# An expert stage written out over its 16 groups, with indirect transfers that take their index columns from the row table

## The edit

The index tiles, the copies into them and the semaphores around them go; the indirect transfers take their index columns from the row table. The stage's loops over groups are written out for all 16 groups on every engine, so that group numbers and waited-for counts are constants. GpSimd's scatter waits for a free `out` slot by a constant count from group 2 on, where it did so from group 4 on.

```diff
-        idx_in, idx_out = ([sb(f"{n}{i}", [P, GC], I32) for i in range(SLOTS_G)] for n in ("idx_in", "idx_out"))
...
         def groups(eng, one):
-            for g in range(SLOTS_G):
-                one(g, g, 0)
-            with eng.Fori(1, NG // SLOTS_G - 1) as i:
-                for s in range(SLOTS_G):
-                    one(SLOTS_G * i + s, s, i)
-            for g in range(NG - SLOTS_G, NG):
+            for g in range(NG):
                 one(g, g % SLOTS_G, g // SLOTS_G)
...
-            with sp.Fori(0, NG // 2 - 1) as i:
-                for s in range(2):
-                    sp.wait_ge(down_psum, GE * (2 * i + s + 1))
-                    load_group(sp, io, 2 * i + s + 2, W1[s], W2[s], loaded[s])
+            for g in range(2, NG):
+                sp.wait_ge(down_psum, GE * (g - 1))
+                load_group(sp, io, g, W1[g % 2], W2[g % 2], loaded[g % 2])
...
-            def indices(dst, g, which, count):
-                pool.tensor_copy(dst[:], tab[:, bass.ds(g, 1), which].rearrange("p g c -> p (g c)")
-                                 ).then_inc(idx_ready, 1)
-                pool.wait_ge(idx_ready, count + 1)
-                pool.sem_inc(pool_passes, 1)
-            def gather(g, s, k, count):
-                if not isinstance(g, int) or g >= SLOTS_G:
+            def gather(g):
+                s = g % SLOTS_G
+                if g >= SLOTS_G:
                     pool.wait_ge(in_psum, g - SLOTS_G + 1)
                     pool.wait_ge(weighed, g - SLOTS_G + 1)
-                indices(idx_in[s], g, 0, count)
                 for c in range(GC):
                     pool.indirect_dma_start(G[s][:, c, :], None, rows,
-                                            bass.IndirectOffsetOnAxis(ap=idx_in[s][:, c:c + 1], axis=0)
+                                            bass.IndirectOffsetOnAxis(ap=tab[:, g, 0, c:c + 1], axis=0)
                                             ).then_inc(gathered[s], 16)
-            def scatter(g, s, k, count):
-                if not isinstance(g, int) or g >= SLOTS_G:
-                    pool.wait_ge(scattered[s % 2], 16 * GC * (2 * k + s // 2 - 1))
-                indices(idx_out[s], g, 1, count)
+            def scatter(g):
+                if g > 1:
+                    pool.wait_ge(scattered[g % 2], 16 * GC * (g // 2))
                 pool.wait_ge(out_ready, g + 1)
-                pool.sem_inc(pool_passes, 1)
                 for c in range(GC):
-                    pool.indirect_dma_start(results, bass.IndirectOffsetOnAxis(ap=idx_out[s][:, c:c + 1], axis=0),
-                                            out[s % 2][:, c, :], None, bounds_check=NZ - 1, oob_is_err=False
-                                            ).then_inc(scattered[s % 2], 16)
+                    pool.indirect_dma_start(results, bass.IndirectOffsetOnAxis(ap=tab[:, g, 1, c:c + 1], axis=0),
+                                            out[g % 2][:, c, :], None, bounds_check=NZ - 1, oob_is_err=False
+                                            ).then_inc(scattered[g % 2], 16)
```

More of the change, by code:

```diff
@@ L968, in experts @@
         own_ready = sem("own_ready")
-        idx_ready, weighed = sem("idx_ready"), sem("weighed")
+        weighed = sem("weighed")
         gathered = [sem(f"gathered{i}") for i in range(SLOTS_G)]
@@ L974, in experts @@
         out_psum, out_ready, scattered = sem("out_psum"), sem("out_ready"), [sem("scattered0"), sem("scattered1")]
-        dve_step, pool_passes = sem("dve_step"), sem("pool_passes")
+        dve_step = sem("dve_step")
         block = ctx.enter_context(nc.Block())
         def groups(eng, one):
-            for g in range(SLOTS_G):
-                one(g, g, 0)
-            with eng.Fori(1, NG // SLOTS_G - 1) as i:
-                for s in range(SLOTS_G):
-                    one(SLOTS_G * i + s, s, i)
-            for g in range(NG - SLOTS_G, NG):
+            for g in range(NG):
                 one(g, g % SLOTS_G, g // SLOTS_G)
@@ L1031, in _ @@
             lead = SLOTS_G - 1
             for g in range(lead):
[L1033 to L1041, removed]
+                gather(g)
+            for g in range(NG):
+                if g + lead < NG:
+                    gather(g + lead)
+                scatter(g)
@@ L1068, in one @@
             def one(g, s, k):
-                first, last = isinstance(g, int) and g == 0, isinstance(g, int) and g == NG - 1
+                first, last = g == 0, g == NG - 1
                 for e in range(GE):
@@ L1095, in finish @@
                 dve.wait_ge(out_psum, g + 1)
-                if not (isinstance(g, int) and g < 2):
+                if g > 1:
                     dve.wait_ge(scattered[s % 2], 16 * GC * (2 * k + s // 2))
```

## The computation

```python
x = x + _layernorm(attention(_layernorm(x)))
x = x + _layernorm(_L0_ffn_ref(_layernorm(x), ...))    # the change acts here
x = x + _layernorm(state_space(_layernorm(x)))
x = x + _layernorm(_L1_ffn_ref(_layernorm(x), ...))

def _L0_ffn_ref(hidden_states, wg, shared_w1, shared_w2, expert_w1, expert_w2):
    ...
    w_topk, idx_topk = jax.lax.top_k(gates, 8)
    ...
    buf = jnp.zeros((64, 160, H), x.dtype).at[se, rank].set(x[st], mode='drop')
    h = jnp.einsum('ech,efh->ecf', buf, expert_w1)
    x1, x2 = jnp.split(h, 2, axis=-1)
    out = jnp.einsum('ecf,ehf->ech', x1 * jax.nn.silu(x2), expert_w2)
    y = out[se, jnp.clip(rank, 0, 159)]
    y = jnp.where(valid[:, None], y * sw[:, None].astype(y.dtype), 0.0)
    combined = jnp.zeros((T, H), x.dtype).at[st].add(y)
    return (shared_out + combined).reshape(B, S, H)
```

## Baseline

| | before |
|---|---|
| time, median of 3 runs | 1121.84 us (1118.54 to 1123.95) |
| the profiled execution, its own time | 1124.79 us |
| span of its profile | 1123.1 us |
| mean granted TensorE clock | 0.864 of full speed |
| busy: TensorE, VectorE, ScalarE, GpSimd | 762.3, 676.0, 361.3, 561.2 us |
| gathers L1015, 80 of them | 77.1 us busy, first at 342.7, last at 546.5 |
| scatters L1027, 80 of them | 79.5 us busy, first at 374.9, last at 579.6 |
| index copies L1002, 16 in and 16 out | 3.4 and 3.2 us busy, 0.21 and 0.20 each |
| first and last `up` of the stage begin (L1142) | 353.0, 566.0 |
| first transfer of `combine` issued | 589.4 |

### One profiled run, no edit

How to read it: one execution, slowest core, us unless ns; L and a number is a source line. 1 busy time by engine, 2 the same in 40 slices (tenths; PEclk the granted TensorE clock), 3 DMA queues, 4 the chain that set the end, 5 groups by cost and what they waited for, 6 DMA issues and landing times. The chain is left out here.

```text
span 1123.1 us, 12813 instructions
## 1 busy us (share of the span) xinstructions
PE 762.3 (68%) x3866; PEld 480.6 (43%) x3867; DVE 676.0 (60%) x1368; ACT 361.3 (32%) x633; POOL 561.2 (50%) x488
## 2 busy tenths in 40 slices
PE   4578887387104998888827297467676772889994
PEld 2234444153004898878827132122222231445552
DVE  4577776668981222222217866999999968412235
ACT  3345566224001332222200138343434420223331
POOL 3965522313105677767731401899999934320024
PEclk9779999769556999989878596699999996789998
DMA  2768593150002576666507144134534203411112
GB/s 56 148 141 163 108 258 160 41 188 1 19 1 55 215 229 238 215 198 212 206 18 300 35 67 73 37 103 101 115 103 102 56 1 123 175 34 35 37 33 64
DMA packets 64925, 125.41 MB, mean 112 GB/s; under 512 B 13202, under 2 KB 39100, under 8 KB 62438
## 3 DMA queue, kind: packets, MB, share of 16 engines
q1 hardware_dynamic: 55862, 111.41, 34.1%
q0 software_dynamic: 7424, 13.32, 4.8%
q10 hardware_dynamic: 1584, 0.01, 0.1%
HBM read 99.64 MB, written 26.99 MB: 113 GB/s over the span
## 5 line engine op out<-in xcount | busy, mean ns | idle before, releaser
L1767 PE MATMUL m_acc<-m_hc,identity 128*128 128x512 f32 x256 | 126.8, 619 | 64.9 <-DVE m_hc L1642 63.2
L1472 POOL TENSOR_TENSOR m_dbu<-m_du,m_bs 128x1024 f32<-128x1024 f32 x64 | 151.6, 2395 | 3.4 <-DVE m_h L1631 3.4
L1631 DVE TENSOR_TENSOR_SCAN m_h<-m_da,m_dbu 128x1024 f32<-128x1024 f32 x64 | 144.2, 2271 | 1.6 <-ACT m_da L1543 1.6
L1091 DVE TENSOR_TENSOR e_a<-e_px,e_silu 128x480 f32<-128x480 f32 x64 | 42.1, 657 | 150.9 <-ACT e_silu L1056 150.9
L1543 ACT ACTIVATE m_da<-m_delta,m_nega 128x510 f32<-128x510 f32 x128 | 83.0, 680 | 118.0 <-DVE m_h L1631 109.7
L451 DVE TENSOR_REDUCE a_mx<-a_s 128x2 f32<-128x512 f32 x128 | 84.0, 688 | 43.4 <-PE a_s L551 42.4
L1767 PEld LDWEIGHTS m_acc<-m_hc,identity 128*128 128x128 f32 x256 | 45.9, 192 | 137.3 <-DVE m_hc L1642 96.0
L1027 POOL DMA_INDIRECT pick_results<-e_out,e_idx_out x80 | 79.5, 994 | 43.2 <-issue 23.7
L414 ACT ACTIVATE a_pt<-a_s 128x512 f32<-128x512 f32 x128 | 74.1, 599 | 64.2 <-PE a_s L563 62.9
L1015 POOL DMA_INDIRECT e_g<-expert_rows,e_idx_in x80 | 77.1, 964 | 32.8 <-issue 19.5
L1056 ACT ACTIVATE e_silu<-e_px 128x480 f32<-128x480 f32 x64 | 36.5, 570 | 133.0 <-PE e_px L1145 133.0
(11 more groups left out here) (357 smaller groups left out, 1529.6 us busy)
## 6 DMA issues: line engine op xcount, KB each, us to landing
w<-in_w1T_dram SPq DMA_DIRECT2D x16, 1536.0 KB
m_bs<-state_inputs SPq DMA_DIRECT2D x16, 1024.0 KB, 8.3
w<-in_w2T_dram SPq DMA_DIRECT2D x16, 768.0 KB
pick_results<-a_zero SPq DMA_DIRECT2D x16, 512.0 KB, 7.1
c_z<-pick_results SPq DMA_DIRECT2D x16, 512.0 KB, 10.0
a_bounce<-a_part SPq DMA_DIRECT2D x8, 768.0 KB, 6.3
m_cs<-state_inputs SPq DMA_DIRECT2D x16, 256.0 KB, 3.3
s_ug<-in_ug_dram SPq DMA_DIRECT2D x1, 3584.0 KB
```

Source lines behind the costliest of these rows:

```text
L1472: pool.tensor_tensor(dBu[m % SRING][:], du[:, :, c * CH:(c + 1) * CH], row, ALU.mult).then_inc(dBu_ready, 1)
L1631: v.tensor_tensor_scan(hst[m % SRING][:].rearrange("p h t -> p (h t)"), dA[m % 2][:].rearrange("p h b t -> p (h b t)"), dBu[m % SRING][:]. ...
L1767: x = pe.matmul(acc[h][:], ident[:], hC[m % HRING][:, h, :], start=False, stop=(n == DS - 1))
```

## Measured

The kernel now needs 1.3% less time.

| | before | after |
|---|---|---|
| time, median of 4 runs each, taken together | 1120.40 us (1118.54 to 1123.95) | 1106.37 us (1103.59 to 1111.64) |
| ratio | | 0.9871, 95% interval 0.9835 to 0.9906 |
| the profiled execution, its own time | 1124.79 us | 1106.09 us |
| span of its profile | 1123.1 us | 1104.3 us |
| experts stage, from SyncE's first issue to the first load of `combine` | 341.57 to 589.36: 247.8 us | 341.21 to 569.70: 228.5 us |

The kernel is faster by 14 us. In the profiled pair, whose own times lie 18.7 us apart, the experts stage is shorter by 19.3 us and the rest hardly differs.

What follows compares the result with a forecast made beforehand. The prediction took GpSimd's turn of gathers and scatters to bound the expert stage's second half. Its terms, 1 + 13 - 3 + 0.9, gave about 12 us saved and a forecast of 1109.5 us, range 1102 to 1118.

Steps and rivals of the forecast that it cites:

- An earlier start by 1 us: Start of the expert stage: the first gather comes about 1 us earlier, shortening TensorE's first wait.
- 13 us of waits for gathers gone: TensorE in the expert stage: of the other 16.1 us of waits for gathers, 13 were expected to go.
- 3 us given back to waits for weights: TensorE in the expert stage: a faster turn meets weight loads more often, which costs 3 us of the gain.
- 0.9 us from the gap ahead of the last scatters: End of the expert stage on GpSimd: one gap before the last scatter saves 0.9 us.
- GpSimd then no longer sets the pace; TensorE with its weight loads does: Expert stage after the change: GpSimd's turn of about 12.8 us falls slightly below TensorE's 13.0 us a group.
- The written-out loops I count as nothing either way: Expert stage loops: writing them out was expected to bring neither gain nor loss.
- the whole 1.6 us a turn: GpSimd's turn: without index copies and their waits, gaps shrink to 0.30 us, saving 0.74 + 0.89 = 1.6 us.
- The feared way to the other side: GpSimd's 160 transfers: wide-table index reads 0.2 us slower each, 32 us against 26 saved, about 1128 us; slower by over 0.5%: 0.04.

## Review

### Why the prediction was right, and which step of it failed

It said about 12 us faster, 1109.5 us with a range of 1102 to 1118; the time was 1106.37 us. The main cause is as it was told: GpSimd's issue of indirect transfers set the pace of the expert stage, and the change shortened GpSimd's turn of five gathers and five scatters from 14.47 to 12.82 us. What shows it: from its first set of scatters to its last set of gathers GpSimd runs through eleven and a half turns with its usual gaps only (one of 1.29 us aside, in the second row), and the length of the stage follows this stretch, in four kernels that differ in GpSimd's gaps (and in how the loops are written):

| profiled execution | turn | first scatter to last set of gathers | stage | the rest of the stage |
|---|---|---|---|---|
| before | 14.47 us | 374.87 to 541.43: 166.6 us | 247.8 us | 81.2 us |
| all loops written out, copies and increments kept | 14.46 us | 372.87 to 539.45: 166.6 us | 248.2 us | 81.6 us |
| all loops written out, only the copies kept | 13.72 us | 372.58 to 530.24: 157.7 us | 239.3 us | 81.6 us |
| after | 12.82 us | 374.00 to 521.47: 147.5 us | 228.5 us | 81.0 us |

The stretch is 19.1 us shorter after than before, and the stage 19.3 us. It begins, in the kernel before, at this row:

```profile
374.87 1.04 POOL L1027 DMA_INDIRECT pick_results<-e_out,e_idx_out  x1 [4.84 <-DVE e_out L1098]
```

TensorE's waits for gathers after its first multiplication fell from 16.1 to 2.3 us. And in the kernel before, with the weight loads of 14 groups left out, the turn stayed at 14.5 us and TensorE still waited 20.9 us for gathers.

The prediction summed up TensorE's time instead. Point by point, against the two profiled executions, where the stage went from 247.8 to 228.5 us:

- An earlier start by 1 us: measured 0.9 (TensorE's first `up` at 352.14 for 353.01 us), of which 0.4 lie ahead of the stage, so 0.5 within it.
- 13 us of waits for gathers gone: measured 13.8.
- 3 us given back to waits for weights: measured 4.7 (9.9 us before, 14.6 after).
- 0.9 us from the gap ahead of the last scatters: the last two sets start 554.83 - 548.39 = 6.44 us apart, for 574.45 - 567.16 = 7.29 us before, so 0.85.
- Left out of the sum: TensorE's own work became shorter, 225.6 us to 217.0, by 8.6 us, with the same instructions. In the stretch from 477 to 502 us the granted clock was 0.86 before and 1.00 after. In the kernel before, after waits of 2.75, 3.31, 3.54 and 4.14 us for gathers, the following five transposes ran for 1.30 to 1.33 us; after waits of 0.75 to 0.84 us the same five took 0.74 to 0.76.

The four terms and this one give 0.5 + 13.8 - 4.7 + 0.85 + 8.6 = 19.05 us, and the stage is 19.3 us shorter. The sum has to come out, since TensorE's time is work and waits; it does not say what each term caused. With all loops written out and the copies and increments kept, TensorE's waits for weights fell from 9.9 to 3.1 us and those for gathers rose from 16.1 to 24.9 us, and the stage took as long as before. The median gain is 14 us, as the profiled execution of before lay 4.4 us above its median. So it is partly luck that the forecast came close to the median: a term was missing that is worth 70% of its sum in the profiled pair. (Its own terms give 1121.84 - 11.9 = 1109.9 us, 0.4 above the time that it names.)

The step that failed first is "GpSimd then no longer sets the pace; TensorE with its weight loads does", and with it the 3 us given back. TensorE needed 12.35 us a group, not 13.0, and GpSimd's turn of 12.82 us stayed the longer one: in the profiled execution GpSimd had no idle stretch above 0.31 us from 374.0 to 540.4 us, and TensorE waited for the last gather. Of its 14.6 us of waits for weights only the last, 1.0 us, lies behind that gather; the others cost the stage nothing there. With the weight loads left out of the kernel after, the stage was 5.3 us shorter, because the last gather was then in use 3.5 us after its issue began in place of 9.6. It is not so in every execution: with GpSimd and SyncE written out and the other loops kept, GpSimd had to wait for late results, 2.57 and 3.71 us at the worst ahead of its last gathers, in an execution of 1113.1 us.

The second step that failed is the cause given for the shorter turn, together with "The written-out loops I count as nothing either way". The prediction put the whole 1.6 us a turn, and so the gain, down to the copies and the waits for them. The runs split it:

- Semaphore increments, 0.75 us a turn. GpSimd's program of before had an increment behind each wait for an index copy and one more behind the wait for the result, 48 in all, on a semaphore that nothing waits for; the change drops them with the loop form. With everything written out and the copies kept, without the increments, the kernel took 1115.48 us, 0.9941 of before (0.9922 to 0.9960), at a turn of 13.72 us. With the increments added to that kernel, and nothing else, it took 1123.31 us, 1.0005 of before (0.9987 to 1.0022), at a turn of 14.46 us. So dropping these increments brings nearly half of the gain.
- Copies, 0.90 us a turn: from 13.72 to 12.82 us, and from 0.9941 to 0.9871 in the ratio. In the profiled stages the increments are worth 8.9 us and the copies 10.8.
- SyncE's loop. It costs nothing while GpSimd is slow, since the written-out kernel with copies and increments is no faster than the one before. Once GpSimd is fast it does: with SyncE's loop put back into the kernel after, the ratio was 0.9932 (0.9889 to 0.9975) in place of 0.9871, and with GpSimd alone changed it was 0.9916 (0.9878 to 0.9954), against 0.9849 (0.9814 to 0.9883) with SyncE written out too. So without the written-out SyncE some 7 us of the gain would have stayed away; the intervals of each pair overlap a little, and the two pairs agree.

The size of the turn, 12.8 us, was right because the prediction read both gaps whole from the trace, copies and increments together.

The feared way to the other side, index columns read slower out of the wide table, did not happen: a gather took 0.96 us on average in both kernels.

What stays open is why TensorE waits longer for weights that are issued from the loop. The instructions differ by 0.15 us a group in their issue, TensorE's waits by about 1 us a group (29.2 us with GpSimd alone changed, 14.6 us in the kernel after, over 13 groups each; with GpSimd and SyncE written out it was 21.6 us in an execution that was slower than its fellows). Executions of the kernels with SyncE's loop also spread widely, from 1103 to 1123 us and beyond, so the same code sometimes has the fast time. Neither the memory, nor the phase between weight loads and indirect transfers, was tried apart.

### What to carry to other kernels

Count the time of one turn on every engine that only issues, gaps included: ten indirect transfers of 0.94 to 1.03 us with 0.30 us between them make 12.8 us, and an engine "50% busy" over the span set the pace of its stage. Follow that engine from its first turn to its last: if nothing holds it up, the saving is that of one turn times their number, here 1.65 us times eleven and a half, and waits of other engines ahead of its last turn don't count. Look at what stands in each gap, since a bookkeeping instruction without a row of its own in the timeline can cost as much as the work beside it, and drop it alone before crediting the larger change. When such a turn is shortened, expect less where another resource begins to hold the engine up, as the weight loads did with SyncE's loop kept.

### What the runs showed of the hardware

**The clock in short waits.** TensorE's time in the stage fell from 225.6 to 217.0 us. The total of its waits alone doesn't decide this: with GpSimd alone changed it waited more than before (29.2 us for weights, where it had been 16.1 for gathers and 9.9 for weights) and was busy for 217.9 us. Two rows of the timeline of TensorE before, the same five transposes after a short and after a long wait for a gather:

```profile
480.87 0.74 PE L1129 MATMUL e_pt<-identity,e_g 128*128 128x128 f32 x5 [0.75 <-DMA e_g<-expert_rows,e_idx_in]
...
496.48 1.30 PE L1129 MATMUL e_pt<-identity,e_g 128*128 128x128 f32 x5 [4.14 <-DMA e_g<-expert_rows,e_idx_in]
```

Two stretches of 25 us from 477 us on, before and then after (us, busy TensorE, weight load, VectorE, ScalarE, GpSimd, granted clock, DMA share, GB/s):

```profile
477.00:502.00 25.00, 19.96 (x131) 19.30 (x130) 6.02 (x12) 5.92 (x11) 17.72 (x22) 0.86 0.63 210
502.00:527.00 25.00, 20.91 (x149) 20.22 (x148) 7.34 (x14) 6.83 (x13) 17.33 (x22) 0.96 0.67 236
```

```profile
477.00:502.00 25.00, 22.97 (x171) 22.55 (x171) 7.25 (x14) 7.45 (x14) 19.05 (x20) 1.00 0.74 246
502.00:527.00 25.00, 24.11 (x180) 23.69 (x179) 7.61 (x15) 8.17 (x16) 19.07 (x20) 1.00 0.72 239
```

Before, the clock is granted at 0.86 and 0.96 on average over the stretch, a mix of its two levels, 1.2 and 2.4 GHz; after, it is at the full 2.4 GHz. TensorE ran more matmuls in the same 25 us (171 and 180 records for 131 and 149). In the kernel after, the half-rate rows behind the start of the stage follow its longest wait, 3.28 us: the first six matmuls of group 9 took 1.82 us in place of 1.05, and the next six 1.81. The length of the last wait alone does not tell either: with the copies and increments in the written-out kernel, waits of 2.85 and 2.80 us were followed by transposes of 0.74 us, where 2.75 us in the kernel before were followed by 1.33; and behind the one of 2.80 us the clock fell only when TensorE had been at work again for a good microsecond (0.79 from 451 to 452 us, 0.50 in the next). The Trainium skill, page "TensorE: Matmul & The Clock Gate", section "Part 1: The HAM clock gate", states that the gate passes half or all of the clock pulses, depending on how busy the engine has been recently. The rows here agree: around the wait of 2.75 us before, the granted clock was 1.00 from 462 to 467 us and 0.50 from 468 to 470 us.

**The landing of a gather beside a weight load.** From the start of the last gather's issue to the transposes that wait for it took 9.6 us with a weight load issued 0.3 us later, and 3.5 us in the same kernel without weight loads; 6.8 and 3.4 us in the kernel before.

**An increment behind a wait on GpSimd.** Ahead of a gather, behind a copy and the wait for it, one increment of a semaphore raises GpSimd's idle time from 0.27 to 0.83 us; ahead of a scatter two of them raise it from 0.81 to 0.99 us. All numbers are constants in both kernels. The copy itself took 0.19 to 0.23 us in all forms. Each time an indirect transfer follows, and its start is what comes later.

**A fast GpSimd and a wider spread.** With GpSimd alone changed, ten executions ranged over 19.5 us (1103.85 to 1123.30), while the kernel with everything written out but the copies kept ranged over 4.4 us in seven (1113.91 to 1118.32). That SyncE's loop makes the spread is not shown: four executions with GpSimd and SyncE written out ranged over 11.7 us (1101.42 to 1113.10), four of the kernel after over 8.1 us.
